# Two-part weights of a top-p graph layer: split in rows and turned by DMA transposes instead of turned on TensorE and split there

### What does this kernel compute?

```python
h = relu(layernorm(x))                      # x: 3327 x 512, f32
S = adj + eye(n)                            # adj: 3327 x 3327, f32
R = S / clip(S.sum(axis=1, keepdims=True), 1e-12)
Xf, Xa, Z = h, h, 0
for s in range(2):
    logits = (Xa @ W1) @ W2 @ (Xa @ W3).T
    A = softmax of each row, over the largest entries whose probability reaches 0.9
    Xf, Xa = R @ Xf, A @ Xa
    Z = Z + Xf @ U1s[s] + Xa @ U2s[s]
out = x + layernorm(h + Z) * gamma + beta
```

### What does the change do?

The turns leave TensorE. ScalarE writes the high part of a chunk as f16 in rows, GpSimd subtracts it from the f32 rows and writes the low part over them, and the sync engine's queue turns each part into the ring with a DMA transpose of its own. The next high part waits for the low part before it, since the parts share the rows' memory. The reciprocal of R's row sums moves from VectorE to GpSimd, where it is an integer seed and four Newton steps. The adjacency rows are loaded chunk by chunk; the orders of work on ScalarE, GpSimd and the sync engine are written anew, the logits of block m+1 are taken inside the search of block m, and the products no longer run LAG chunks behind. The buffers for reloaded chunks of R go from four to three.

```diff
-    LAG = 3
+    RING_R = 3
+    LOGITS_AT, TURN_AT = -1, 1
+        def parts_of(c):
+            s, kind, n, q = block_at(c)
+            k = 2 if kind == "R" else n % len(E[s])
+            rows = (E0, E1, AD)[k]
+            a, w = q * CHUNK, len(blocks[q]) * P
+            halfs = rows[:, :].bitcast(f16)
+            hi = halfs[:, 2 * a - w:2 * a] if q else first_hi[s][n % 2 if s else k]
+            return rows[:, a:a + w], hi, halfs[:, 2 * a:2 * a + w]
...
         def _(sp):
+            def turn(c):
+                slot, m = c % RING, len(blocks[c % NG])
+                _, hi, lo = parts_of(c)
+                sp.wait_ge(hi_made, c + 1)
+                if c >= RING:
+                    sp.wait_ge(used, c - RING + 1)
+                stored = stores_before(c, slot)
+                if stored:
+                    sp.wait_ge(slot_stored[slot], 16 * stored)
+                sp.dma_start_transpose(ring[slot][:, 0:m, :], hi).then_inc(landed[slot], 16)
+                sp.wait_ge(parted, c + 1)
+                sp.dma_start_transpose(ring[slot][:, m:2 * m, :], lo).then_inc(landed[slot], 16)
...
+            for c in range(C0 + 16):
+                for kind, n in order0:
+                    q = c - first_of(kind, n) - 2
+                    if kind == "R" and 0 <= q < NG - 1:
                         store_rt(n, q)
+                        if q > 0 and n + 1 < T:
+                            load_adj(n + 1, q - 1)
...
+                if c < C0:
+                    turn(c)
...
         def _(pool):
+            def lo_part(c):
+                whole, hi, lo = parts_of(c)
+                pool.wait_ge(hi_made, c + 1)
+                nc.gpsimd.tensor_tensor(lo, whole, hi, ALU.subtract).then_inc(parted, 1)
+            def adj_recip_of(n):
+                pool.wait_ge(adj_summed, 2 * (n + 1))
+                nc.gpsimd.tensor_tensor(col["row_sum"], adj_part[0], adj_part[1], ALU.add)
+                pool.drain()
...
+                for k in range(4):
+                    nc.gpsimd.tensor_scalar(tmp_r, col["row_scale"], col["row_sum"], 2.0, ALU.mult, ALU.subtract)
+                    pool.drain()
+                    last = nc.gpsimd.tensor_scalar(col["row_scale"], tmp_r, col["row_scale"], -1.0, ALU.mult, ALU.mult)
...
         def _(act):
             def hi_part(c):
                 s, kind, n, q = block_at(c)
+                if kind == "R":
+                    act.wait_ge(adj_scaled, 2 * (n + 1))
+                elif s == 0:
+                    act.wait_ge(mask_made, n + 1)
+                else:
+                    act.wait_ge(kept_made, c - C0 + 1)
+                if q > 0:
+                    act.wait_ge(parted, c)
+                whole, hi, _ = parts_of(c)
+                nc.scalar.activation(hi, whole, ACT.Copy).then_inc(hi_made, 1)
-            def lo_part(c):
-                act.wait_ge(hi_taken, c + 1)
-                nc.scalar.activation(ring[slot][:, 0:m, P:2 * P], pT[c % 2][:, 0:m, :], ACT.Copy).then_inc(lo_left, 1)
+            def parts_of_R(n):
+                c = first_of("R", n)
+                hi_part(c)
...
+                if n >= 1:
+                    new_rows_of_Xa(0, n - 1)
+                if n + 1 < T:
+                    exp(0, n + 1, 0)
+                hi_part(c + 4)
...
+            def parts_of_A(n):
+                c = first_of("A", n)
+                for q in range(5):
+                    hi_part(c + q)
+                new_rows_of_Xf(0, n)
+                hi_part(c + 5)
+                take_xT(T + x_number(0, "R", n))
+                hi_part(c + 6)
+                for h in range(2):
+                    adj_sum(n + 1, h)
+                for h in range(2):
+                    adj_scale(n + 1, h)
...
         def _(dve):
             def search0(i, z_of=None, logits_of=None):
...
                 window(e, i % 2)
-                if adj_of is not None:
-                    adj_recip_of(adj_of)
+                if logits_of is not None:
+                    take_logits(0, logits_of)
...
         def _(pe):
-            def turn(c):
-            def take_hi(c):
...
             def group_products(c):
-                pe.wait_ge(lo_left, c + 1)
+                pe.wait_ge(landed[c % RING], landed_by(c % RING, c))
```

More of the change, by code:

```diff
@@ L105, in build_top_p_gnn @@
         U2 = sb("U2", [P, DC, D], f32)
-        RT = [U1[:, k, :].bitcast(f16).rearrange("p (b c) -> p b c", c=2 * P) for k in range(RING)]
+        RT = [U1[:, k, :].bitcast(f16).rearrange("p (b c) -> p b c", c=P) for k in range(RING_R)]
         E0, E1 = sb("E0", [P, NP], f32), sb("E1", [P, NP], f32)
@@ L113, in build_top_p_gnn @@
         choice = masked[:, :].bitcast(bf16)
-        unread = sb("unread", [P, N], u8)
-        ring = [sb(f"ring{i}", [P, GB, 2 * P], f16) for i in range(RING)]
+        unread = sb("unread", [P, 3328], u8)
+        first_hi = ([unread[:, k * 2 * CHUNK:(k + 1) * 2 * CHUNK].bitcast(f16) for k in range(3)],
+                    [U1[:, RING_R, k * CHUNK // 2:(k + 1) * CHUNK // 2].bitcast(f16) for k in range(2)])
+        ring = [sb(f"ring{i}", [P, 2 * GB, P], f16) for i in range(RING)]
         XN = [sb(f"XN{i}", [P, D], f32) for i in range(2)]
@@ L154, in build_top_p_gnn @@
         var_y, root_y, tmp_y, seed_y = [more_cols[:, 16 + k:17 + k] for k in range(4)]
-        side, factor = [more_cols[:, 20 + k:21 + k] for k in range(2)]
+        side, factor, seed_r, tmp_r = [more_cols[:, k:k + 1] for k in (20, 21, 27, 28)]
         middle = [more_cols[:, 22 + k:23 + k] for k in range(LEVELS)]
@@ L172, in build_top_p_gnn @@
         q_in = [sem("q_in0"), sem("q_in1")]
-        z_in, adj_in, rt_in = sem("z_in"), sem("adj_in"), [sem(f"rt_in{i}") for i in range(RING)]
+        z_in, adj_in, rt_in = sem("z_in"), sem("adj_in"), [sem(f"rt_in{i}") for i in range(RING_R)]
         ident_made, consts_made = sem("ident_made"), sem("consts_made")
@@ L181, in build_top_p_gnn @@
         t_moved, checked = sem("t_moved"), sem("checked")
-        turned, hi_made, hi_taken = sem("turned"), sem("hi_made"), sem("hi_taken")
-        lo_left, used = sem("lo_left"), sem("used")
+        hi_made, parted, used = sem("hi_made"), sem("parted"), sem("used")
+        landed = [sem(f"landed{i}") for i in range(RING)]
         RT_used = sem("RT_used")
@@ L203, in x_number, with landed_by, wait_landed, adj_parts @@
             return place[kind, n] if s == 0 else NB + 2 * n + (kind == "A")
+        def parts_of(c):
[6 more added lines that the diff above has]
+            return rows[:, a:a + w], hi, halfs[:, 2 * a:2 * a + w]
+        def landed_by(slot, c):
+            return 32 * len(range(slot, c + 1, RING))
+        def wait_landed(eng, c):
+            for slot in range(RING):
+                eng.wait_ge(landed[slot], landed_by(slot, c))
+        def adj_parts(n):
+            return 1 + NG * n if n < T - 1 else 1 + NG * (n - 1) + NG * (len(TAIL_PARTS) + 1)
         x_chunks = (range(0, 4), range(4, 14), range(14, T - 1))
@@ L293, in _ @@
             load_z(0, 0)
[L295 to L310, removed]
-                        store_rt(n, q)
[L312 to L316, removed]
+            for c in range(C0 + 16):
+                for kind, n in order0:
+                    q = c - first_of(kind, n) - 2
+                    if kind == "R" and 0 <= q < NG - 1:
+                        store_rt(n, q)
+                        if q > 0 and n + 1 < T:
+                            load_adj(n + 1, q - 1)
+                        if q == NG - 2:
+                            store_rt(n, q + 1)
+                            if n + 1 < T:
+                                load_adj(n + 1, q)
+                                load_adj(n + 1, q + 1)
+                if c < C0:
+                    turn(c)
+                if c == RING:
+                    load_q(0, 2)
+                for kind, n in order0:
+                    at = c - last_of(kind, n)
+                    if kind == "A" and at == 9:
+                        store_xa(n)
+                    if kind == "A" and at == 7 and n + 3 < T:
+                        load_q(0, n + 3)
+                    if kind == "A" and at == 12:
+                        store_qk(1, n, qk_parts)
+                    if kind == "A" and at == 15 and n + 1 < T:
+                        store_z(n)
+                        load_z(0, n + 1)
             load_K(1)
@@ L327, in load_rt @@
                 r = n * NG + q
[L328 to L331, removed]
+                m = len(blocks[q])
+                if r >= RING_R:
+                    sp.wait_ge(RT_used, r - RING_R + 1)
+                sp.dma_start(RT[r % RING_R][:, 0:2 * m, :], rt_dram[n, :, 2 * q * GB:2 * (q * GB + m), :]).then_inc(rt_in[r % RING_R], 16)
             def load_U(kind, n):
@@ L359, in _ @@
             sp.wait_ge(z_added, NB)
-            for q in range(RING):
+            for q in range(RING_R):
                 load_rt(0, q)
@@ L365, in _ @@
```

(231 more changed lines are left out.)

105 lines of the change are left out of this document (26 added, 79 removed).

### What does the profiler show before the change?

The page is one execution under the profiler, slowest core; times in us unless marked ns, Lnnn a source line. Parts: engine busy times, 40 slices in busy tenths (PEclk is TensorE's granted clock), DMA queues, the critical chain, the costliest instruction groups (busy, mean ns, idle before and its releaser), DMA issues. The chain is left out here.

```text
span 3347.1 us, 43375 instructions
## 1 busy us (share of the span) xinstructions
PE 2895.2 (86%) x13650; PEld 1474.1 (44%) x13650; DVE 2507.8 (75%) x5234; ACT 2088.3 (62%) x3231; POOL 1033.3 (31%) x865
## 2 busy tenths in 40 slices
PE   4559995799999999999976467999999999999997
PEld 3424552355555555555532233444444444444443
DVE  4386768767676767676735888888888888888882
ACT  4434442344454545444426566999999999999961
POOL 3401211121111111121200005555546464646464
PEclk7679997899999999999988788999999999999999
DMA  5311211121222212121205011222222222222222
GB/s 187 98 44 64 98 61 47 54 98 64 83 79 73 89 67 94 64 98 64 95 30 175 22 47 58 81 92 82 91 82 89 91 82 92 91 92 80 91 86 73
DMA packets 150853, 271.38 MB, mean 81 GB/s; under 512 B 28940, under 2 KB 48908, under 8 KB 147209
## 3 DMA queue, kind: packets, MB, share of 16 engines
q1 hardware_dynamic: 150536, 267.89, 24.3%
HBM read 188.60 MB, written 79.23 MB: 80 GB/s over the span
## 5 line engine op out<-in xcount | busy, mean ns | idle before, releaser
L589 ACT ACTIVATE ring<-pT 128x512 f16<-128x512 f32 (+1 forms) x546 | 307.6, 563 | 761.2 <-PE pT L1121 760.2
L763 DVE SCALAR_TENSOR_TENSOR masked<-E,cols 128x3327 bf16<-128x3327 f32 x166 | 615.8, 3710 | 22.2 <-POOL E L444 8.0
L1135 PE MATMUL pA<-XA,ring 128*128 128x512 f16 x1352 | 517.2, 383 | 61.7 <-ACT XN L606 61.7
L1136 PE MATMUL pA<-XA,ring 128*128 128x512 f16 x1352 | 516.7, 382 | 0.0
L1137 PE MATMUL pA<-XA,ring 128*128 128x512 f16 x1352 | 516.4, 382 | 0.0
L1111 PE MATMUL pL<-K,qs 128*128 128x512 bf16 (+1 forms) x1092 | 266.0, 379 | 157.1 <-DVE E L752 125.6
L1072 PE MATMUL pZ<-U,xT 128*128 128x512 f32 x832 | 375.9, 595 | 3.5 <-DMA U<-in_L_gnn_U_dram 2.9
L431 POOL TENSOR_TENSOR xah<-XN,xah 128x512 f16<-128x512 f32 x26 | 98.0, 3768 | 840.7 <-ACT XN L606 840.7
L595 ACT ACTIVATE ring<-pT 128x512 f16<-128x512 f32 (+1 forms) x546 | 309.4, 567 | 0.0
L444 POOL TENSOR_TENSOR E<-masked,E 128x512 f32<-128x512 bf16 (+1 forms) x126 | 133.2, 1093 | 515.8 <-DVEq L1031 515.8
L1121 PE MATMUL pT<-ident,E 128*128 128x128 f32 x1144 | 179.5, 277 | 125.2 <-DVE cols L997 54.1
(11 more groups left out here) (197 smaller groups left out, 5534.5 us busy)
## 6 DMA issues: line engine op xcount, KB each, us to landing
U<-in_L_gnn_U_dram SPq DMA_DIRECT2D x54, 1024.0 KB, 5.2
AD<-in_adj_dram SPq DMA_DIRECT2D x25, 1663.5 KB, 7.3
rt_dram<-ring SPq DMA_DIRECT2D x156, 256.0 KB, 2.3
U<-rt_dram SPq DMA_DIRECT2D x156, 256.0 KB, 2.7
zt<-h_plus_z SPq DMA_DIRECT2D x52, 256.0 KB, 2.9
h_plus_z<-XN SPq DMA_DIRECT2D x26, 256.0 KB, 2.3
xa_next<-xah SPq DMA_DIRECT2D x26, 256.0 KB, 2.0
h_plus_z<-zt SPq DMA_DIRECT2D x26, 256.0 KB, 2.3
```

The source lines that it names most:

```text
L589: nc.scalar.activation(ring[slot][:, 0:m, 0:P], pT[c % 2][:, 0:m, :], ACT.Copy).then_inc(hi_made, 1)
L763: nc.vector.scalar_tensor_tensor(out=choice[:, 0:N], in0=e, scalar=c["t"], in1=e, op0=ALU.is_gt, op1=ALU.mult, accum_out=c["mass"])
L1135: nc.tensor.matmul(acc[:, :], w[:, 0:P], xhi, start=(b == 0), stop=False)
L1136: nc.tensor.matmul(acc[:, :], w[:, 0:P], xlo, start=False, stop=False)
```

### How fast was the old version?

| what | before |
|---|---|
| time, median of 3 runs | 3347.1 us (3345.73 to 3348.8) |
| the profiled execution | 3349.11 us, its span 3347.1 us |
| TensorE, VectorE, ScalarE, GpSimd busy | 86%, 75%, 62%, 31% |
| mean granted clock of TensorE | 0.945 of full speed |
| one pair R(n), A(n) in step 0, from one low part of the new rows to the next (964.59 to 1021.88 us) | 57.3 us |
| a 256 KB store of a ring buffer, median from issue to landing | 2.3 us |
| a GpSimd operation on one 128x1 column, means of its lines | 0.19 to 1.79 us |

### Did it help?

The kernel now needs 5.9% more time.

The changed kernel took 3543.59 us (median of 4, 3520.44 to 3565.69) against 3346.41 us for the kernel before: 1.0594 times as long, 95% interval 1.052 to 1.0667. Its profiled execution is the fastest of the four, 3520.44 us with a span of 3518.7 us.

A forecast was written before the change was run, and what follows sets the result against it. It expected the high part and subtraction chain to hold step 0 at 54 to 57 us a pair, no gain in step 1, and the turning transfers' queue to add 100 us: 3440 us from about 3347, range 3120 to 4250.

The forecast's parts named there:

- The step that failed: Both steps' 28 turning transfers a pair, through one queue in order: about 61 us a pair, 100 us more in all.
- the chain with the subtraction: Step 0: ScalarE's high part, GpSimd's subtraction, next high part, fourteen times a pair without overlap between chunks; 54 to 57 us.
- TensorE is relieved by about 12 us a pair: Step 0: turns and minus-identity products leave TensorE, 12.1 us a pair, which then needs about 42 us; little is kept.
- Four of A's seven subtractions wait under threshold passes: Step 0, A's seven chunks: four subtractions under VectorE's passes at 4.6 us, three others at 2, together 24 us a pair.
- adjacency rows 13 to 16: Step 0, after A's chunks: sum, reciprocal of about a dozen small GpSimd operations and scaling of the next rows, 13 to 16 us.
- the term for R: Step 0, end of the pair: seven chunks of R with exp between them, 17 us.
- The transfers at 2 us each: Sync queue: 28 turning transfers fill 56 us a pair, about 61 with other work; 100 us more, or 700 at 3 us each.
- Step 1: no gain: Step 1: VectorE and ScalarE are as full as TensorE, and GpSimd gets seven subtractions more; no gain.
- The strongest way to the other side: Transfers keep up, subtractions fall into gaps: a step 0 pair takes 49 us, about 3140 us in all; faster 0.33.

### Why was the prediction right on the direction and wrong on the cost behind it?

The forecast was slower, 3440 us in a range of 3120 to 4250; the kernel took 3543.59 us, 197 us more than before where 93 were forecast. The main cause is the subtraction on GpSimd, which takes turns with VectorE. With the low part written by ScalarE as a scaled copy, so without the subtraction, and with all 28 turning transfers of a pair of row blocks left in, the kernel took 3275.21 us: 268 us less, and 71 less than the kernel before. (That kernel leaves the true low part out; it shows the cost and is no replacement.) With the subtraction left on GpSimd but cut to 32 of 512 columns it took 3399.41 us: 144 of the 268 us hang on the subtraction's length, 124 stay as long as it waits for VectorE's passes.

The step that failed is where the forecast put its loss. It put all of it, about 100 us, on the turning transfers, which cost nothing that these runs show. It priced the chain with the subtraction as even with the pair before in step 0, and the subtraction as nothing in step 1; in the profiled executions step 0 lost 65.6 us and step 1 100.7. That the direction came out is luck.

- "TensorE is relieved by about 12 us a pair, and little of it is kept, because a chain of high part, subtraction and next high part takes over." The chain is right: between 350 and 1650 us ScalarE waited 386.5 us for the subtraction on A's rows, and the pair went from 57.3 to 59.9 us; with ScalarE writing the low part it took 53.9. The 12 us are too much. The busy times of TensorE's groups overlap: before, they add up to 1897 us in that stretch, in which the engine was busy for 1222, so the rows of the turns count for more than their share. A pair's busy time fell by 5 us, from 53.9 (1222 us in 22.7 pairs) to 49.0 (1064 in 21.7), and not to 42, at a granted clock of 0.92 instead of 0.98.
- "Four of A's seven subtractions wait under threshold passes, 24 us; adjacency rows 13 to 16; R's chunks 17; 54 to 57 in all." The trace has 21.2, 11.3 and 22.7, and 4.6 more. (Of the four, two wait under threshold passes and two under the shorter passes behind them, hence 21.2.) What failed is the term for R. ScalarE makes R's last chunk only after it has taken the query out of PSUM, and waited 7.46 us there for TensorE (from 1052.5 to 1059.9 us in that pair); and the splitting of the query, which also runs on GpSimd, sits in front of A's first subtraction and met one of VectorE's passes itself (a 128x128 cast took 3.50 us, 0.29 when free). The sum left both out.
- "The transfers at 2 us each fill 56 us a pair and make it 61, 100 us in all." This step failed. A turning transfer holds its queue 1.2 to 1.3 us, 28 x 1.23 = 34 us of a 59.9 us pair. Without half of them the kernel took 3529.03 us, 1.0562 of before against 1.0594: no difference. All of the forecast's 93 us stood on this term, so the forecast of slower rested on a cost that these runs do not show. (The sum also takes 5 us a pair for the queue's other work at 2 us a transfer and leaves it out at 3; with it, 3 us would have been about 820 more and not 700.)
- "Step 1: no gain, VectorE and ScalarE are as full as TensorE." No gain was right, no loss was not: step 1 took 1674.6 us instead of 1573.9, more than half of the 172 us by which the profiled span grew, and 1576.1 with the subtraction off GpSimd. The step read GpSimd's seven subtractions a block as harmless because it was idle for half the time. But the two engines hold each other up: VectorE's chain sets the block there, and a GpSimd operation that has waited through a pass runs in the gap behind it, where VectorE's next small operation waits in turn. VectorE's timeline in a step 1 block, before:

```profile
2554.18 7.09 DVE L845 TENSOR_TENSOR_SCAN masked<-masked 128x3327 uint16<-128x3327 uint16 x1
2561.34 0.22 DVE L847 SCALAR_TENSOR_TENSOR cols<-masked,cols 128x1 f32<-128x1 uint16 x1
...
2562.10 0.21 DVE L852 SCALAR_TENSOR_TENSOR cols<-cols 128x1 f32<-128x1 f32 x1
```

and after:

```profile
2530.79 0.65 DVE L912 SCALAR_TENSOR_TENSOR cols<-cols 128x1 f32<-128x1 f32 x1
...
2551.48 7.50 DVE L989 TENSOR_TENSOR_SCAN masked<-masked 128x3327 uint16<-128x3327 uint16 x1
2559.05 1.01 DVE L991 SCALAR_TENSOR_TENSOR cols<-masked,cols 128x1 f32<-128x1 uint16 x1
...
2560.39 1.09 DVE L996 SCALAR_TENSOR_TENSOR cols<-cols 128x1 f32<-128x1 f32 x1
```

  with GpSimd beside it, after:

```profile
2527.43 3.99 POOL L482 TENSOR_TENSOR E<-E 128x512 f16<-128x512 f32 x1 [0.80 <-ACT E L692]
...
2553.49 6.55 POOL L563 TENSOR_TENSOR zt<-zt,w 128x512 f32<-128x512 f32 x1
2560.19 1.28 POOL L565 TENSOR_TENSOR xah<-zt,xah 128x512 f32<-128x512 f32 x1
```

  The subtraction of 2527.43 ends at 2531.42, VectorE's operation of 2530.79 at 2531.44. The other two of GpSimd's lines are the end of the output rows: before, they were done at 2547.85, ahead of the scan; behind seven subtractions they fall under the scan and behind it, to 2560.04 and 2561.47, and VectorE's two columns end at 2560.06 and 2561.48.

  The block of VectorE's chain went from 54.3 us (2516.60 to 2570.90) to 58.9 (2511.18 to 2570.07). Of the 4.6 us, the three passes have 1.4 (13.2 to 14.6 us), the scan and the small operations behind it 1.9 (11.0 to 12.9), and the stretch with the logits 1.4: 0.8 in the logits, which TensorE made at a granted clock of 0.50 (1.2 GHz) after 10 us without work, and 0.5 in a small operation behind them that met a subtraction. The share of the clock was not to be had alone: with extra products that kept TensorE busy and the clock at 1.00, step 1 took 1677.7 us, because GpSimd then came late with the next block of Z, which VectorE waited for.
- "The strongest way to the other side: the transfers keep up and the subtractions fall into gaps, 3140 us." The first half came true. The second did not: A's chunks become ready when VectorE turns to the passes of the next block.

The Trainium skill's page "SBUF — State Buffer", section "Who interferes with whom", says that a VectorE instruction with two inputs in SBUF contends with a GpSimd instruction that reads SBUF, for a shared pair of ports that is an exclusive lock. The trace agrees: the pass names its rows as both inputs, and a subtraction of 32 columns, 0.24 us when free, took 2.95 under it and ended 0.1 us behind it.

What stays open: how much of step 0's loss is R's wait for the query, which was read off the trace and not taken away by a run; what sets the pair at 53.9 us once the subtraction is off GpSimd; and 23 us between the profiled execution (3520 us), from which the steps are read, and the median (3544). Where the extra products were put into step 1 alone, step 0 took 12 us more than in the profiled execution, so part of the 23 may be step 0's own spread.

### What carries over to other kernels?

Before moving elementwise work to an idle GpSimd, look at what VectorE runs at the moment when that work becomes ready: under the long two-input passes here each operation lasted until the pass had ended, however short it was, and VectorE paid in its gaps, so idle time of GpSimd in the busy table was no room. A wait for a DMA in the list of waits is followed one step up before the DMA is blamed; here the transfer was waiting for the subtraction, and leaving out half of the transfers changed nothing. ScalarE, which showed no such waits, copied a chunk of the same size in 0.63 us, under the passes and beside them (a copy with one input, not a subtraction). And the busy times of TensorE's groups overlap, so what a change takes off that engine is not their sum.

### What did the runs show of the hardware that was not expected?

- One turning transfer of 128x512 f16 (128 KB) inside SBUF: 1.2 to 1.3 us of its queue and 2.5 to 2.7 us to landing, beside 2.4 us for a 256 KB store. The DMA engines' share rose with them from 24.3% to 46.4% of the span, which cost nothing that these runs show.
- The waiting shows at each size that ran, from 128x512 down to one column: a GpSimd operation on 128x1 took 7.02 us under the 7.09 us scan and 0.34 to 0.37 free.
- The mean granted clock fell with the change from 0.945 to 0.886, and TensorE's busy share from 86% to 76%; raising the clock in step 1 with extra products (0.92 over the run) saved nothing beyond the spread of the runs.
